# Graph attention with two layer norms: x loaded two chunks sooner in the norms, and the reciprocals made in two parts

**Profiler page.** One profiled execution on the slowest core, in us unless ns is written; L12 is line 12 of the kernel. 1 busy time (PEld: TensorE's weight loads), 2 busy tenths in 40 slices (PEclk: granted clock), 3 DMA queues, 4 the chain that ended last, 5 costly groups with the idle time before them and its releaser, 6 DMA issues.

```text
span 4906.0 us, 90395 instructions
## 1 busy us (share of the span) xinstructions
PE 2839.6 (58%) x17001; PEld 2558.6 (52%) x17002; DVE 3756.9 (77%) x8807; ACT 1706.7 (35%) x4942; POOL 3157.2 (64%) x3292
## 2 busy tenths in 40 slices
PE   0212546666666666666666666666666666666660
PEld 0212325665655556566555565665555566655550
DVE  9999997777777777777777777777777777777777
ACT  7776432222222222222222222222222222222226
POOL 0000007777777777777777777777777777777767
PEclk9555877777787887777788777778877777787775
DMA  1000213333333333333333333333333333333333
GB/s 36 0 0 0 88 63 105 105 105 105 105 105 105 105 105 105 105 105 105 105 105 105 105 105 105 105 105 105 105 105 105 105 105 105 105 105 105 105 106 90
DMA packets 208262, 458.71 MB, mean 93 GB/s; under 512 B 53994, under 2 KB 104678, under 8 KB 208102
## 3 DMA queue, kind: packets, MB, share of 16 engines
q0 software_dynamic: 154752, 422.78, 30.2%
q1 hardware_dynamic: 53478, 35.58, 2.4%
HBM read 438.90 MB, written 19.25 MB: 93 GB/s over the span
## 4 chain that ended last, share of the span: by engine, by line
DVE 26%; POOL 23%; issue 21%; DMA 20%; PE 6%; DVEq 2%; ACT 2%; POOLq 1%; ACTq 0%; SPq 0%
POOL kv L410 22%; DMA kv<-kv_rows,ring 19%; DVE keys L746 6%; DVE keys L747 6%; DVE acc L906 5%; PE psum L667 3%; DVE wgt L898 2%; PE psum L678 2%; DVE att L891 1%; DVE att L886 1%; ACT onehotT L531 1%; ACT keys L567 1%; DVE keys L762 1%; DVE keys L763 1%; DVEq L906 1%
## 5 line engine op out<-in xcount | busy, mean ns | idle before, releaser
L410 POOL DMA_INDIRECT kv<-kv_rows,ring x3224 | 3054.2, 947 | 1236.1 <-issue 824.3
L667 PE MATMUL psum<-q_nodes,onehotT 128*128 x6448 | 1200.3, 344 | 1403.0 <-ACT onehotT L531 1400.3
L667 PEld LDWEIGHTS psum<-q_nodes,onehotT 128*128 128x128 f32 x6448 | 1009.1, 239 | 1591.5 <-issue 1591.5
L678 PE MATMUL psum<-wgt,onehot 128*128 128x136 f32 x6448 | 1303.3, 364 | 6.2 <-DVE wgt L898 6.2
L882 DVE TENSOR_TENSOR prod<-kv,psum 128x512 f32<-128x512 f32 x806 | 554.6, 688 | 918.3 <-DMA kv<-kv_rows,ring 795.0
L678 PEld LDWEIGHTS psum<-wgt,onehot 128*128 128x128 f32 x6448 | 1173.2, 264 | 7.0 <-DVE wgt L898 7.0
L524 ACT ACTIVATE psum<-att 128x32 f32<-128x32 f32 x806 | 162.0, 201 | 2861.6 <-DVE att L891 2016.3
L906 DVE TENSOR_TENSOR acc<-acc,psum 128x136 f32 x3224 | 941.6, 292 | 113.9 <-PE psum L678 0.7
L898 DVE TENSOR_TENSOR wgt<-kv,psum 128x512 f32<-128x512 f32 x806 | 550.5, 683 | 68.6 <-issue 35.4
L873 DVE TENSOR_TENSOR onehot<-psum,ring 128x512 bf16<-128x512 f32 x806 | 551.0, 684 | 0.4 <-ACT psum L524 0.3
L886 DVE TENSOR_REDUCE att<-prod 128x32 f32<-128x512 f32 x806 | 547.3, 679 | 0.1
(11 more groups left out here) (106 smaller groups left out, 1121.9 us busy)
## 6 DMA issues: line engine op xcount, KB each, us to landing
kv<-kv_rows,ring POOLq DMA_INDIRECT x3224
kv_rows<-wgt SPq DMA_DIRECT2D x98, 128.0 KB, 1.7
kv<-in_x SPq DMA_DIRECT2D x26, 448.0 KB, 4.4
out<-keys SPq DMA_DIRECT2D x13, 448.0 KB, 3.3
acc<-in_src SPq DMA_DIRECT2D x1, 1562.5 KB, 7.2
acc<-in_dst SPq DMA_DIRECT2D x1, 781.5 KB, 10.2
acc<-in_dst SPq DMA_DIRECT2D x1, 781.0 KB, 8.6
kv<-in_x SPq DMA_DIRECT2D x2, 384.0 KB, 3.5
```

Of the source, the lines that this page charges most:

```text
L410: pool.indirect_dma_start(kv[:, j, t, :], None, kv_dram, bass.IndirectOffsetOnAxis(ap=ring[:, j, R_IDX, t:t + 1], axis=0)).then_inc(gather ...
L667: ins = pe.matmul(bank(2 + j % 2)[:, t * D:(t + 1) * D], onehotT[:, j % 2, t * P:(t + 1) * P], q_nodes[:, bass.ds(at[t], D)], start=True, ...
L678: ins = pe.matmul(seg(j, t), onehot32[:, j % 2, t * P:(t + 1) * P], wgt[:, j % 2, t, :], start=True, stop=True)
```

**Old kernel.**

| | before |
|---|---|
| time, median of 3 runs | 4909.44 us (4907.45 to 4910.89) |
| the profiled execution: its time, its span | 4909.15 us, 4906.0 us |
| busy over the span: VectorE, GpSimd, TensorE, ScalarE | 77%, 64%, 58%, 35% |
| granted TensorE clock, mean | 0.771 |
| L1024 in the norms: busy, idle ahead of it | 15.3 us, 20.9 us, of which 20.8 us ended by loads of x |
| L430, L432 and L434 on GpSimd in the norms | 29.0 us each, 14 instructions each |
| L567 on ScalarE in the norms | 77.2 us, 196 instructions |

**Computes.**

```python
q = (embeds[rows] @ qTrans).reshape(e, 8, 16)      # k, v from embeds[cols] in the same way
att = jnp.exp(jnp.clip(jnp.einsum('ehd,ehd->eh', q, k), -10.0, 10.0))
att = att / (segment_sum(att, rows)[rows] + 1e-08)
res = segment_sum((att[:, :, None] * v).reshape(e, d), rows) + embeds
mu, var = mean(res), var(res)                       # along the features
out = (res - mu) * rsqrt(var + 1e-06) * ln_scale + ln_bias
x = _layernorm(x + out)
```

**Patch.** In SyncE's program the loads of chunks 4 and 5 go out ahead of the first store, and behind the store of chunk c now stands the load of chunk c + 6. The loop over the first twelve chunks is written out. A load still waits for `res2` of the chunk that had its buffer. On VectorE the reciprocal of all denominators is split: the seven blocks of chunk 0 ahead of the chunks, the other 91 at the end of chunk 0's step.

```diff
             for c in range(4):
                 load_again(c, c, True, False)
-            with sp.Fori(0, FIN // 4 - 1) as i:
-                for u in range(4):
-                    store(i * 4 + u, u, True)
-                    load_again(i * 4 + 4 + u, u, True, True)
-            for c in range(4 * (FIN // 4 - 1), FIN):
+            for c in range(4, 6):
+                load_again(c, c % 4, True, True)
+            for c in range(FIN):
                 store(c, c % 4, c < FIN - 1)
-                if c + 4 < FIN:
-                    load_again(c + 4, c % 4, c + 4 < FIN - 1, True)
+                if c + 6 < FIN:
+                    load_again(c + 6, (c + 6) % 4, c + 6 < FIN - 1, True)
...
-            dve.reciprocal(recips, acc[:, :].rearrange("p (b w) -> p b w", w=WD)[:, :, D:WD]).then_inc(recip_done, 1)
-            dve.wait_ge(recip_done, 1)
+            def invert(lo, hi, n):
+                dve.reciprocal(recips[:, lo:hi, :], acc[:, lo * WD:hi * WD].rearrange("p (b w) -> p b w", w=WD)[:, :, D:WD]).then_inc(recip_done, 1)
+                dve.wait_ge(recip_done, n)
+
+            invert(0, XC, 1)
...
                 if old:
                     aggregate(v, 16, chain_2, (c - 2) * STEPS_2 + 1, var2)
+                if not loop and c == 0:
+                    invert(XC, NB, 2)
```

**Estimate beforehand.** VectorE was taken to set the pace in the norms, the last 130 us. Gains of 9.7 us (stalls) and 0.7 us (stores), less 0.1 us (split), made 10.3 us: 4909.44 to about 4899.1 us, range 4895.5 to 4902.5.

**Effect.** About level: a run takes 0.18% less time than it did.

| | before | after |
|---|---|---|
| time, median of 16 runs each | 4907.65 us (4906.27 to 4911.28) | 4898.78 us (4897.69 to 4902.72) |
| ratio after/before, 95% interval | | 0.9982 [0.9974, 0.9989] |
| profiled execution: time, span | 4909.15 us, 4906.0 us | 4900.98 us, 4897.9 us |
| idle ahead of the add of x, ended by loads | 20.8 us | 2.0 us |
| the same, ended by stores | 0 | 9.9 us |

The kernel is 8.9 us faster by the medians, or 0.18%. The forecast was 4899.1 us; the interval of the ratio has the 0.2% bound inside it.

A forecast was written before the change was run, and what follows sets the result against it.

The forecast's parts named there:

- the 0.2% bound: Whole kernel: 9.8 us; chances 0.56 of faster by over it, 0.42 within it, 0.02 slower by over it.
- The load leaves the path and the store stays on it: VectorE's stalled adds of x: the load's wait goes, the store's stays; chunk 4's add starts at 4806.65, 2.0 us won.
- 9.7 us for the stalls: Norms, every second add of x: five stalls gain 1.95 us each, their distance falling from 17.2 to about 15.3 us.
- 0.7 us for the written-out stores: SyncE's straight-line stores in the norms: each may go out a little sooner, 0.7 us in all by estimate.
- The chunks between the stalls keep VectorE's pace of 6.48 us: Norms, the chunk between two stalled ones: already runs at VectorE's own 6.48 us and stays so.
- The split of the reciprocal costs about 0.1 us: VectorE, chunks 0 to 3: serial there, so splitting wins nothing and one more instruction costs about 0.1 us.
- The risk that early loads stretch the stores: Stores on the path: early loads fall into their transfers, stretching each from 3.3 to 5.8 us, which gives 4912 us.

**Why the prediction was right in its mechanism and in the total, and wrong on the split.**

The main cause of the measured 8.9 us (4907.65 to 4898.78 us) is that the load of x for chunk c + 4 no longer goes out behind the store of chunk c. The stretch of the norms from VectorE's add of x (L1024) of chunk 3 to that of chunk 12 fell from 79.28 to 68.39 us, by 10.9 us. With the loads moved, SyncE's loop written out as in the change, and the reciprocal left whole, the kernel took 4896.89 us against 4907.57, and 68.61 us in that stretch; with the loop written out and nothing else the stretch was 77.62 us, so that 9.0 us of the gain belong to the place of the loads. The split of the reciprocal, made at the same time, gave 2.0 us back.

- **The load leaves the path and the store stays on it: right.** The prediction said that VectorE's stall at every second add of x would shrink and not vanish, because the add writes the buffer from which the store four chunks back is read. In the trace the five stalls fell from 3.8 to 4.3 us each, ended by loads, to 1.8 to 2.0 us each, ended by stores. That these are two waits for one instruction was shown by storing from another buffer, so that the add waits for no store: with the loads late, behind the stores as before, the waiting stayed (19.9 us for loads), and with the loads moved it vanished (0.2 us) and the kernel took 4886.77 us.
- **The size of that step: 9.7 us for the stalls and 0.7 us for the written-out stores were said, together 10.4; 10.9 us came.** The 9.7 us are five times 1.95 us, while the prediction's own reading of the first stall gives 2.03 us (the add starting at 4806.65 us, where the store was taken to land, in place of 4808.68), which would make 10.2 us. The 0.7 us were not worked out from a row. The distance of two stalled chunks went from 17.2 us (4808.68 to 4825.89) to 15.0 (4809.17 to 4824.15), where 15.3 was said. The stores landed in 3.1 us and not 3.3, and each went out 0.01 to 0.02 us behind its normalisation in place of 0.17 to 0.19. The Trainium skill, SBUF — State Buffer, in the section on the DMA setup-cost knee, fits a transfer's time as 2 us plus bytes over 436 GB/s; for 448 KB that gives an estimate of 3.05 us. The stores on the path after the change agree with it, with 2.97 to 3.16 us. The loads of the same size do not: they took 3.8 us, and 4.6 before. By that page, most of the 2 us is the wait until the last byte is confirmed; no run here separates this part. What writing out SyncE's loop brings by itself stays open: alone it gave 77.62 us where kernels with the loop and late loads gave 77.88 to 79.28.
- **The chunks between the stalls keep VectorE's pace of 6.48 us: right.** They take 6.45 to 6.66 us after.
- **The split of the reciprocal costs about 0.1 us: wrong, and this is the step that failed.** It costs 2.15 us in the profile (24.06 us from the first reciprocal to the add of chunk 3 instead of 21.91), and 1.96 us over the norms between the kernels with and without it, both with the loads moved (121.31 and 119.35). The prediction counted VectorE's work, which is nearly the same, and took VectorE to be busy without a break in chunks 0 to 3. But the whole reciprocal of 5.06 us had stood in front of the first add while the first load of x was under way. With 0.51 us in its place the add waited 1.96 us for that load, and the other 4.68 us of reciprocal still had to be done behind it. With x loaded ahead of the scale and the bias the wait was gone, and the norms took 119.25 us. The second instruction as such then cost 0.2 us (22.13 against 21.91 us to chunk 3), near the 0.1 that was said; the wait is the term that was left out.
- **The sum: 10.3 us were forecast, 8.76 us came in the norms of the two profiles and 8.9 us in the medians.** The stalls gave 0.5 us more than said and the split took 2 us more. That the forecast of 4899.1 us still lies 0.3 us from the measured 4898.78 is partly luck: its base was 4909.44, the median of three runs, and sixteen runs have 4907.65. The measured gain of 0.18% lies within the 0.2% bound, which had a chance of 0.42, against 0.56 for a gain beyond it.
- **The risk that early loads stretch the stores did not show.** The prediction put a stretched store at 5.8 us, a length that none of its rows gives. A load goes out 1.6 to 3.2 us behind a store of 3.1 us, so the two overlap by part at most; the stores on the path took 2.97 to 3.16 us.

**What to carry to other kernels.**

When a stall is ended by a transfer, look for the second wait of the same instruction before counting the stall as gain: here the add waited for a load and for a store, and removing the wait for the load left 2 of 4 us. Splitting a long instruction so that its users start sooner helps only if the engine doesn't have to do the rest anyway, and it can uncover a load that the long instruction had hidden. Where a stage is 130 us of 4900, compare the stage's own stretches in the traces, since the rest varies by several microseconds from run to run.

**What the runs showed of the hardware.**

Two loads of 64 KB each (one row broadcast to 128 partitions) issued just ahead of a load of 448 KB made that load land 6.7 us after its issue instead of 3.7, far more than their share of the bytes; they themselves landed in 3.8 and 5.4 us. The seven kernels that issue them first, with one such load traced in each, have 6.6 to 6.9 us, and the one that issues them behind it has the 3.7. This fits the account of the Trainium skill, DMA: Bandwidth & Descriptors, in the section on queues, rings and completion order, that each transfer engine consumes the descriptors of one issuing queue in ring order. No run here shows why the two small loads are slow.

With all loads of x behind stores, the stretch from chunk 3 to chunk 12 varied by 1.7 us over four kernels (77.62 to 79.28 us), and with early loads by 0.4 us over three (68.25 to 68.61). These are different kernels with one trace each, so what the edits and what chance add to the spread stays open.
